# A three-stage block (experts, attention, experts) on one core: the products of zeros on TensorE moved and added to, and the order of the work of four engines changed

**Profile.** One profiled execution on the slowest core, in us unless ns is written; L12 is line 12 of the kernel. 1 busy time (PEld: TensorE's weight loads), 2 busy tenths in 40 slices (PEclk: granted clock), 3 DMA queues, 4 the chain that ended last, 5 costly groups with the idle time before them and its releaser, 6 DMA issues.

```text
span 168.6 us, 2482 instructions
## 1 busy us (share of the span) xinstructions
PE 147.1 (87%) x576; PEld 83.3 (49%) x576; DVE 136.7 (81%) x558; ACT 120.3 (71%) x303; POOL 103.0 (61%) x183
## 2 busy tenths in 40 slices
PE   0899999999798477199999997999999999999970
PEld 0445545353343233054845664786777845463320
DVE  1738999999999998997899999988354199998981
ACT  2225978968589654983999579967998568967650
POOL 1322998999897639755544055044308249898784
PEclk9999999999999789858999999999999999999997
DMA  4940000000000000000000000000000000011021
GB/s 87 361 178 2 0 0 0 4 6 0 0 0 0 0 0 0 2 0 0 4 0 2 0 0 0 0 4 0 2 0 4 0 0 2 2 62 64 2 91 31
DMA packets 2464, 3.83 MB, mean 23 GB/s; under 512 B 273, under 2 KB 1297, under 8 KB 2450
## 3 DMA queue, kind: packets, MB, share of 16 engines
q1 hardware_dynamic: 1872, 2.76, 4.8%
q10 hardware_dynamic: 578, 0.92, 1.6%
HBM read 2.64 MB, written 1.05 MB: 22 GB/s over the span
## 4 chain that ended last, share of the span: by engine, by line
PE 51%; DVE 23%; ACT 11%; POOL 7%; issue 4%; DMA 2%; POOLq 0%; SPq 0%; DVEq 0%; ACTq 0%
DVE acc L693 10%; PE bank L372 7%; PE bank L279 7%; PE bank L362 6%; PE bank L298 5%; PE bank L310 5%; PE bank L311 4%; PE bank L260 3%; DVE stats_a L576 2%; PE bank L351 2%; DMA cons<-in_consts 2%; PE bank L237 2%; PE bank L352 2%; POOL pair L1637 2%; POOL psum L1643 2%
## 5 line engine op out<-in xcount | busy, mean ns | idle before, releaser
L1280 ACT ACTIVATE prod<-bank,gate 128x128 f32<-128x128 f32 x128 | 36.4, 371 | 9.6 <-PE bank L298 6.9
L279 PE MATMUL bank<-wexpf,xnT 128*128 128x512 f32 x64 | 33.7, 608 | 1.6 <-DVE acc L693 1.5
L693 DVE SCALAR_TENSOR_TENSOR acc<-bank,gate,acc 128x128 f32<-128x128 f32 x96 | 33.0, 344 | 1.6
L298 PE MATMUL bank<-wexpf,xnT 128*128 128x512 f32 x64 | 32.3, 595 | 0.0
L1637 POOL TENSOR_TENSOR pair<-prod 128x256 f32<-128x256 f32 x32 | 23.3, 733 | 3.8 <-ACT prod L1280 3.8
L1593 POOL TENSOR_TENSOR rstd_a<-veps_a,mhalf 128x4 f32<-128x4 f32 x12 | 13.2, 1102 | 11.6 <-DVE veps_a L748 6.2
L372 PEld LDWEIGHTS bank<-watt,kf 128*128 128x128 f32 x128 | 15.9, 192 | 3.6 <-issue 3.2
L298 PEld LDWEIGHTS bank<-wexpf,xnT 128*128 128x128 f32 x64 | 11.5, 190 | 12.3 <-issue 11.3
L362 PE MATMUL bank<-xk,watt 128*128 128x512 f32 x32 | 16.7, 605 | 0.8 <-ACT rl L1356 0.8
L1673 POOL TENSOR_TENSOR X<-rkv,xs 128x512 f32<-128x512 f32 x4 | 5.4, 1348 | 19.6 <-DVE rkv L836 19.6
L1254 ACT ACTIVATE xn<-X,shift_m,rstd_m 128x128 f32<-128x128 f32 x32 | 14.6, 491 | 2.8 <-POOL shift_m L1612 2.8
(11 more groups left out here) (126 smaller groups left out, 314.2 us busy)
## 6 DMA issues: line engine op xcount, KB each, us to landing
watt<-in_w_att SPq DMA_DIRECT2D x1, 832.0 KB, 8.4
y_out<-X SPq DMA_DIRECT2D x3, 256.0 KB, 2.3
X<-in_x_in ACTq DMA_DIRECT2D x2, 256.0 KB, 7.0
wexp<-in_w_exp SPq DMA_DIRECT2D x1, 256.0 KB, 4.4
wexp<-in_w_exp ACTq DMA_DIRECT2D x1, 256.0 KB, 4.5
X<-in_x_in SPq DMA_DIRECT2D x1, 256.0 KB, 5.3
y_out<-X SPq DMA_DIRECT2D x4, 64.0 KB, 1.6
X<-in_x_in ACTq DMA_DIRECT2D x1, 128.0 KB, 4.0
```

Of the source, the lines that this page charges most:

```text
L279: pe.matmul(expert_banks(f, b, t)[0][:, :], slot(xnT, b, t * C, C), wexpf[:, 0:HALF * C], start=True, stop=True).then_inc(m["lo"], 1)
L298: pe.matmul(expert_banks(f, b, t)[1][:, :], slot(xnT, b, t * C, C), wexpf[:, HALF * C:E * C], start=True, stop=True).then_inc(m["hi"], 1)
L693: dve.scalar_tensor_tensor(mine, expert_banks(f, b, t)[0][:, e * C:(e + 1) * C], gates_of(gate, b)[:, t * E + e:t * E + e + 1], mine if e ...
L1280: i = act.activation(prod[:, o:o + C], expert_banks(f, b, t)[1][:, e * C:(e + 1) * C], ACT.Copy, scale=gates_of(gate, b)[:, t * E + HALF + ...
```

**Timings so far.**

| | us |
|---|---|
| median of 3 runs (lowest, highest) | 170.41 (169.28, 173.3) |
| the profiled execution, its own time | 170.43 |
| its span in the trace | 168.6 |
| busy: TensorE / VectorE / ScalarE / GpSimd | 147.1 / 136.7 / 120.3 / 103.0 |
| share of the last chain: TensorE / VectorE / ScalarE / GpSimd | 51% / 23% / 11% / 7% |

**Task.**

```python
def moe(x):                                   # 8 experts, the 2 best for each token
    gates = softmax(x @ Wg + bg)
    topk_gates, idx = top_k(gates, 2); topk_gates /= sum(topk_gates)
    expert_out = einsum('nd,edo->neo', x, We) + be
    return sum(expert_out[idx] * topk_gates)

def att(x):
    x = ln(x, ln0); h = ln(x, ln1); xx = time_shift(h)
    k, v, sr = (mix(h, xx, tm) @ W.T for ...)  # sr through a sigmoid
    x = x + (sr * wkv(w, time_first, k, v)) @ Wo.T
    h2 = ln(x, ln2); xx2 = time_shift(h2)
    kf = relu(mix(h2, xx2, cmk) @ Wfk.T) ** 2
    return x + sigmoid(mix(h2, xx2, cmr) @ Wfr.T) * (kf @ Wfv.T)
```

**Patch.**

`warm_up` is called first in TensorE's list instead of behind the first expert stage. A new `keep_clock(bank, n)` multiplies zeros, `n` products of 128 columns; it is called with 3 ahead of `att_r(0)`, with 3 ahead of `att_k(1)`, and with 12 behind `att_v(1)`, where it first waits for the sums of tile 2 of the last sequence. The calls in the lists of all four engines stand in a new order; no other call is added or taken away. At the start `fold_exp` comes behind the transposes, and `make_decay` behind `moe_nm(0, 0)`; two expert products of the last sequence come behind `att_hT(1, ...)`, and `att_hT(2, ...)` behind `att_r(1)`. The diff, cut (TensorE's list up to the second expert stage, then parts of the lists of VectorE, ScalarE and GpSimd):

```diff
--- before.py
+++ after.py
@@ -222,6 +222,14 @@
                 for _ in range(WARM_UP):
                     pe.matmul(ps_o[:, :], zeros[:, 0:C], zeros[:, :], start=True, stop=True)
 
+            def keep_clock(bank, n):
+
+
+                if bank is ps_lo:
+                    pe.wait_ge(moe[0]["combine"][TILES - 2], HALF * BATCHES)
+                for _ in range(n):
+                    pe.matmul(bank[:, 0:C], zeros[:, 0:C], zeros[:, 0:C], start=True, stop=True)
+
             def fold_gate():
 
                 pe.wait_ge(s_con, 16)
@@ -374,45 +382,46 @@
                 mm.then_inc(a["kv"], 1)
 
             pe.wait_ge(s_pres, 6)
-            fold_gate()
+            warm_up()
             fold_bias(0)
             fold_bias(1)
-            fold_exp(0)
+            fold_gate()
             moe_transpose(0, 0, 0)
             moe_transpose(0, 0, 1)
             moe_transpose(0, 0, 2)
             moe_transpose(0, 0, 3)
+            fold_exp(0)
+            moe_logits(0, 0)
             fold_exp(1)
-            moe_logits(0, 0)
-            moe_hi(0, 0, 0)
             moe_transpose(0, 1, 0)
-            moe_lo(0, 0, 0)
             moe_transpose(0, 1, 1)
             moe_transpose(0, 1, 2)
             moe_transpose(0, 1, 3)
+            moe_lo(0, 0, 0)
             moe_lo(0, 0, 1)
+            moe_logits(0, 1)
+            moe_hi(0, 0, 0)
+            moe_transpose(0, 2, 0)
             moe_hi(0, 0, 1)
-            moe_logits(0, 1)
             moe_lo(0, 0, 2)
+            moe_transpose(0, 2, 1)
             moe_hi(0, 0, 2)
-            moe_transpose(0, 2, 0)
-            moe_transpose(0, 2, 1)
             moe_transpose(0, 2, 2)
+            moe_lo(0, 0, 3)
             moe_hi(0, 0, 3)
-            moe_lo(0, 0, 3)
+            moe_hi(0, 1, 0)
             moe_transpose(0, 2, 3)
             moe_lo(0, 1, 0)
-            moe_hi(0, 1, 0)
+            moe_hi(0, 1, 1)
             moe_logits(0, 2)
             moe_lo(0, 1, 1)
-            moe_hi(0, 1, 1)
+            moe_hi(0, 1, 2)
             moe_transpose(0, 3, 0)
+            moe_transpose(0, 3, 1)
             moe_lo(0, 1, 2)
-            moe_hi(0, 1, 2)
-            moe_transpose(0, 3, 1)
             moe_transpose(0, 3, 2)
+            moe_transpose(0, 3, 3)
             moe_hi(0, 1, 3)
-            moe_transpose(0, 3, 3)
             moe_lo(0, 1, 3)
             moe_hi(0, 2, 0)
             moe_lo(0, 2, 0)
@@ -422,90 +431,92 @@
             moe_hi(0, 2, 2)
             moe_lo(0, 2, 2)
             moe_hi(0, 2, 3)
-            moe_lo(0, 2, 3)
-            moe_hi(0, 3, 0)
             att_hT(0, 0)
-            moe_lo(0, 3, 0)
             att_hT(0, 1)
             att_hT(0, 2)
             att_hT(0, 3)
+            moe_lo(0, 2, 3)
+            att_k(0)
+            moe_lo(0, 3, 0)
             moe_lo(0, 3, 1)
-            att_k(0)
+            moe_hi(0, 3, 0)
+            att_v(0)
+            moe_hi(0, 3, 1)
             moe_lo(0, 3, 2)
-            moe_hi(0, 3, 1)
-            att_v(0)
-            moe_hi(0, 3, 2)
-            moe_hi(0, 3, 3)
             moe_lo(0, 3, 3)
-            warm_up()
+            keep_clock(ps_o, 3)
+            att_r(0)
             att_hT(1, 0)
-            att_r(0)
             att_hT(1, 1)
             att_hT(1, 2)
             att_hT(1, 3)
+            moe_hi(0, 3, 2)
+            moe_hi(0, 3, 3)
+            keep_clock(ps_o, 3)
             att_k(1)
             att_o(0)
             att_v(1)
-            att_hT(2, 0)
-            att_hT(2, 1)
+            keep_clock(ps_lo, 12)
             att_h2T(0, 0)
             att_h2T(0, 1)
-            att_hT(2, 2)
-            att_hT(2, 3)
             att_h2T(0, 2)
             att_h2T(0, 3)
             att_r(1)
+            att_hT(2, 0)
+            att_kf(0, 0)
+            att_hT(2, 1)
+            att_hT(2, 2)
+            att_hT(2, 3)
+            att_r2(0)
             att_k(2)
-            att_kf(0, 0)
-            att_r2(0)
             att_kf(0, 1)
             att_kv(0, 0)
             att_o(1)
             att_kf(0, 2)
             att_v(2)
+            att_kv(0, 1)
             att_kf(0, 3)
-            att_kv(0, 1)
             att_hT(3, 0)
+            att_r(2)
             att_kv(0, 2)
-            att_r(2)
             att_h2T(1, 0)
+            att_hT(3, 1)
             att_h2T(1, 1)
-            att_hT(3, 1)
             att_hT(3, 2)
             att_hT(3, 3)
             att_h2T(1, 2)
             att_h2T(1, 3)
             att_kv(0, 3)
             att_k(3)
+            att_kf(1, 0)
             att_r2(1)
-            att_kf(1, 0)
+            att_kf(1, 1)
             att_o(2)
-            att_kf(1, 1)
             att_v(3)
             att_kf(1, 2)
             att_kv(1, 0)
             att_kf(1, 3)
+            att_kv(1, 1)
             att_r(3)
             att_h2T(2, 0)
+            moe_transpose(1, 0, 0)
             att_h2T(2, 1)
             att_h2T(2, 2)
             att_h2T(2, 3)
-            att_kv(1, 1)
             att_kv(1, 2)
+            moe_transpose(1, 0, 1)
             att_kv(1, 3)
-            moe_transpose(1, 0, 0)
-            moe_transpose(1, 0, 1)
...
@@ -847,8 +858,8 @@
             moe_stats(0, 0, 3)
             moe_aggr(0, 0)
             moe_veps(0, 0)
+            moe_nm(0, 0)
             make_decay()
-            moe_nm(0, 0)
             moe_stats(0, 1, 0)
             moe_stats(0, 1, 1)
             moe_stats(0, 1, 2)
@@ -856,17 +867,19 @@
             moe_aggr(0, 1)
             moe_stats(0, 2, 0)
             moe_veps(0, 1)
-            fold_gate_add()
-            fold_exp_add(0)
             moe_nm(0, 1)
             moe_stats(0, 2, 1)
             moe_stats(0, 2, 2)
+            fold_gate_add()
             moe_stats(0, 2, 3)
-            fold_exp_add(1)
+            moe_stats(0, 3, 0)
+            moe_aggr(0, 2)
+            fold_exp_add(0)
             gate_max(0, 0)
             gate_sub(0, 0)
-            moe_aggr(0, 2)
             moe_veps(0, 2)
+            moe_stats(0, 3, 1)
+            moe_stats(0, 3, 2)
             gate_top(0, 0)
             gate_sum(0, 0)
             gate_never(0, 0)
@@ -875,206 +888,204 @@
             moe_nm(0, 2)
             gate_chosen(0, 0)
             gate_out(0, 0)
...
+            att_veps3(0)
+            moe_combine(0, 3, 3, 0)
+            att_stats2(2, 2)
             att_stats(3, 1)
-            att_aggr3(0)
+            att_stats2(2, 3)
+            moe_combine(0, 3, 3, 1)
+            att_aggr2(2)
+            moe_combine(0, 3, 3, 2)
+            att_nm3(0)
+            att_nm2(2)
             moe_combine(0, 3, 3, 3)
-            att_nm2(2)
-            att_veps3(0)
+            att_veps2(2)
+            att_ev(1)
+            att_sumB(1)
+            att_e2v(1)
             att_stats(3, 2)
-            att_e2v(1)
             att_stats(3, 3)
-            att_nm3(0)
-            att_ev(1)
+            att_sumA(1)
...
-            moe_scale(0, 2, 3)
             att_n1(0, 0)
             att_n1(0, 1)
             att_n1(0, 2)
             att_n1(0, 3)
             att_h1(0)
+            moe_scale(0, 2, 2)
             att_n2(1, 0)
             att_n2(1, 1)
             att_n2(1, 2)
+            att_n2(1, 3)
+            moe_scale(0, 2, 3)
+            att_relu_q(0)
+            att_relu_z(0)
+            att_exp_d(0)
             moe_scale(0, 3, 0)
-            att_n2(1, 3)
-            moe_scale(0, 3, 1)
-            att_relu_q(0)
-            att_exp_d(0)
-            att_relu_z(0)
             att_exp_z(0)
-            moe_scale(0, 3, 2)
             att_n1(1, 0)
-            att_n2(2, 0)
-            att_n2(2, 1)
             att_n1(1, 1)
             att_n1(1, 2)
             att_n1(1, 3)
-            att_n2(2, 2)
+            moe_scale(0, 3, 1)
+            moe_scale(0, 3, 2)
             att_h1(1)
             att_tanh(0)
+            att_n2(2, 0)
+            att_n2(2, 1)
+            att_n2(2, 2)
             att_n2(2, 3)
             moe_scale(0, 3, 3)
             att_relu_z(1)
-            att_exp_z(1)
             att_relu_q(1)
             att_exp_d(1)
+            att_exp_z(1)
+            att_n3(0, 0)
+            att_n3(0, 1)
+            att_n3(0, 2)
+            att_n3(0, 3)
+            att_h2(0)
+            att_a2(0)
             att_n1(2, 0)
             att_n1(2, 1)
...
@@ -1690,82 +1701,82 @@
             moe_pair(0, 0, 0)
             moe_pair(0, 0, 1)
             moe_psum(0, 0, 0)
+            moe_psum(0, 0, 1)
+            moe_out(0, 0, 0)
             moe_pair(0, 0, 2)
-            moe_out(0, 0, 0)
+            moe_out(0, 0, 1)
+            moe_psum(0, 0, 2)
             moe_pow(0, 3)
             moe_pair(0, 0, 3)
-            moe_psum(0, 0, 1)
+            moe_out(0, 0, 2)
+            moe_psum(0, 0, 3)
             moe_shift(0, 3)
-            moe_out(0, 0, 1)
-            moe_psum(0, 0, 2)
-            moe_psum(0, 0, 3)
+            moe_out(0, 0, 3)
             moe_pair(0, 1, 0)
-            moe_out(0, 0, 2)
-            moe_out(0, 0, 3)
```

(259 more changed lines are left out.)

240 lines of the change are left out of this document (92 added, 148 removed).

**After the run.** Run time went down by 1.4%.

| | before | after |
|---|---|---|
| median, us (lowest to highest) | 169.84 (169.01 to 173.3, 4 runs) | 167.27 (167.05 to 167.52, 4 runs) |
| ratio after / before, 95% interval | | 0.9857 (0.981 to 0.9905) |
| span of the profiled execution, us | 168.6 | 165.3 |
| TensorE busy, us (matmuls) | 147.1 (576) | 153.0 (612) |

The change makes the kernel 1.4% faster. TensorE does each float32 product as two matmuls: the 18 products of keep_clock are the 36 matmuls more. The next fence is from the page of the changed kernel: TensorE's busy line, the clock in 40 slices, and the chain that ended last by engine.

A forecast was written before the change was run, and what follows sets the result against it. It took a mixed path: VectorE almost always busy up to 52 us, TensorE from 80 us, all engines waiting in turn between. 170.4 - 2 (start) - 3 (middle) = 165.4 us; predicted 165.5, range 161.5 to 170 us.

The forecast's parts named there:

- the likeliest case: Whole kernel: 165.5 us, with faster by over 2% at 0.62, within 2% at 0.28, slower at 0.10.
- the order: Calls of all four engines: the new order by itself counted as nothing, with a wide error either way.
- the clock at att_r(0): Middle: two line 310 pairs at 1.72 us would take 0.86 at full clock; att_r(0) loses 1.7 us on the chain.
- the warm-up at the start: Start: slow time falls before the constants arrive; about 1.9 us from line 237, up to 1 from the first fold.
- the middle: Attention stage: 4.0 us lost at half clock behind two pauses; 3 us counted as won if the clock holds.
- The clock at att_r(1): Middle: att_r(1) loses 1.7 us to two half-speed pairs; transposes around att_r(0) and att_r(1) about 0.6 more.
- The start term: Start: VectorE, with 1.26 us of work in 4 us from 8 on, can take up some 2 us of gain.
- The pauses ahead of att_r(0) and of the transposes: Middle: behind pauses of 2.67 and 4.08 us the granted clock is at half; zeros fill much of both.
- what is won up to 80 us reaches the end: From 80 us: TensorE has no gaps, so what is won before it reaches the end.
- The way to the other side: Ahead of att_h2T(0): twelve products and new order hold up TensorE, clock drops anyway; 172 to 174 us; slower, 0.10.

**Why the prediction held, and which of its steps failed.**

The time fell as forecast, and 167.27 us lies in the range of 161.5 to 170; the likeliest case, 165.5 us, was 1.8 us too low. Three of its terms missed: the order, counted as nothing, the clock at att_r(0), and the warm-up at the start. They missed in opposite ways, so that the sum came as near as it did is in part luck.

**The main cause of the outcome is the new order.** The prediction counted the order by itself as nothing. That was its largest miss. The new order with no product of zeros took 167.92 us (166.53 to 169.51) where the kernel before took 172.1 us (170.63 to 172.62) on that chip, and the changed kernel takes 167.3. Split by stretch, between the profiled executions before and after: 2.51 us are won before att_k(0) starts, 2.04 us between att_k(0) and att_r(0), then 0.49 us are lost up to att_r(1), 0.76 us up to att_v(2), and 0.20 us behind it. That is 3.10 of the 3.3 us of the two spans. The prediction had 2 us for the start and 3 for the middle; the start gave 2.5, some 2 of it by the order as the traces without a warm-up have it, and the middle, from att_k(0) to att_v(2), 0.8. The early front isn't enough by itself: with the new order up to 62 us and the old one behind, att_r(0) was as early as in the changed kernel (52.97 us), and the kernel took 171.67 us, ratio 0.9968 (0.989 to 1.0045) to the one before. And the order isn't the only way: the zeros in the old order took 168.2 us.

**The 2.04 us are a matter of place in an in-order list.** Before, att_r(0) stood behind a transpose of the next sequence. This is VectorE, GpSimd and ScalarE in the kernel before (timeline):

```profile
54.53 0.68 DVE L784 TENSOR_TENSOR ww<-bank,ww 128x512 f32<-128x512 f32 x1
...
55.86 0.48 POOL L1612 TENSOR_TENSOR shift_a<-nmean_a,rstd_a 128x4 f32<-128x4 f32 x1
...
56.37 0.49 ACT L1293 ACTIVATE n<-X,shift_a,rstd_a 128x128 f32<-128x128 f32 x1 [1.91 <-POOL shift_a L1612]
```

What att_r(0) needs was there at 55.21 us (54.53 + 0.68), but the norm that the transpose ahead of it waits for ended at 56.86, and att_r(0) started at 57.25 us, at half clock. In the new order it stands ahead of the transposes and starts right behind its input. With that one call moved in the old order, it started 10.63 us behind att_k(0) instead of 12.52, behind a pause of 1.03 instead of 2.67 us, at full clock; so the pause that cost the clock was one of order. The Trainium skill says in Trainium Architecture — The Big Picture, section Inside one NeuronCore, that each engine has its own instruction stream and meets the others only at semaphores; these numbers agree, as the wait of a call that isn't needed yet holds the one behind it.

**Why the clock at att_r(0) was worth little.** The prediction took 1.7 us for it, from the chain of before. The pairs did get faster, 0.86 for 1.71 us, but the way from att_r(0) to att_r(1) took 16.73 us after and 16.24 before. VectorE was busy for all of the 14 us from 56 on, where it had been busy for 13.10, and the chain from 57.5 to 69.3 us is its own. With the call moved alone in the old order this stretch even grew to 17.50 us, and the kernel took 169.95 us, ratio 0.9985 (0.9931 to 1.0039): no gain shown. The step that failed: a slow product on the old chain was taken at full price, while the second engine, 0.9 us of idle time away, takes its place once it is fast.

**The clock at att_r(1) was priced rightly in the traces, but the changed kernel got a part of it.** The prediction counted 1.7 us and something for the transposes. Between att_r(1) and att_v(2) the new order took 13.37 us without keep_clock, with both pairs slow, 12.27 us as changed, with one slow, and 10.84 us without the warm-up, with none: 2.5 us in all, of which 1.1 came. The old order with the new zeros took 9.59 us where the kernel before took 11.51, and its time was 168.2 us (ratio 0.9768, 0.9688 to 0.9848). So twelve products of zeros in a pause of 4 us do hold the clock in some executions and half hold it in others. The Trainium skill says in TensorE: Matmul & The Clock Gate, section What's actually happening, that the array's clock is gated by how busy the engine has been lately. At the pauses the traces agree: behind them the clock is at 1.2 GHz (granted 0.5), where a pair takes 1.71 us, and at 2.4 GHz it takes 0.86. At the start they don't: the clock fell at 9.57 us with TensorE busy 3.98 of the 4 us from 4 on and idle for 0.26 us behind them.

**The start term was mis-sized.** The prediction gave 2 us to the warm-up: 1.9 from the bias products and up to 1 from the fold behind them. The bias products fell from 3.76 to 2.04 us. But the clock fell again at 9.57 us, the pair of the fold there took 1.92 us, and the products were at half speed until about 15.7 us. In the new order the first expert product started at 15.87 and 16.00 us in the two traces without a warm-up and at 15.27 to 15.72 us in the four with it, and att_k(0) at 42.68 and 43.74 against 41.89 to 42.50 us. That is about 1 us, as large as the scatter of the start, and it didn't reach the end: the changed kernel without its warm-up took 166.57 us (166.1 to 166.63), 0.7 us less than with it.

Where these 0.7 us come from stays open. In the traces the kernel without the warm-up has full speed at att_r(1), worth 1.4 us there, against 0.46 us lost at att_k(0). But the clock doesn't settle it: two of its executions had a mean clock of 0.971 and two of 0.996 and 0.998, at spans of 164.7, 164.7, 164.3 and 164.7 us, and two of the four executions of the changed kernel had 0.997 instead of 0.96, at 165.6 and 165.7 instead of 165.3 us. This mean also leaves out the slow time at the start that only the durations show.

**What the prediction had right.** The pauses ahead of att_r(0) and of the transposes cost the clock; what is won up to 80 us reaches the end, as all nine kernels of the traces need 77.3 to 77.6 us from att_v(2) to the last product. The way to the other side, zeros that hold up TensorE, didn't come: the pause they fill has 1.81 us left behind them. The gain is lost by order: with the old order put back behind 62 us, att_r(1) stood behind the transposes of sequence 2 and started 2.94 us later than in the changed kernel on the same chip, and the last product came 2.95 us later.

**What stays open.** About 2 us at att_k(0) come from the order of the front (42.68 and 43.74 against 45.68 and 44.73 us, all without a warm-up). In the new VectorE list the statistics of the first attention tiles stand ahead of more of the expert sums, which would do it; no run isolates that. And the changed kernel's gain can be had in another way: the old order with the new zeros and the one call moved took 167.38 us, beside 167.37 us of the changed one on the same chip. The order and the zeros are two ways to much the same gain: about 168 us with either, 167.3 with both.

**What to carry to other kernels.**

In an in-order list, look first for a critical call that stands behind one whose input is later: compare the time its own inputs were ready with the time it started. Ask this before filling a pause with idle work, since moving the call may remove the pause, and with it the fall of the clock. And price a slow instruction on the chain only up to the idle time that the next engine has in that stretch; here it was busy 13.1 of 14 us, and faster products in front of it bought nothing in that stretch. And read the speed of TensorE from the durations of like products as well as from the clock row.

**What the runs showed of the hardware.**

- The clock row can read 1.00 while products run at half speed. From 4 to 12 us in the kernel before, four matmuls of 512 columns took 3.76 us and a pair 2.08 us, where such a pair took 1.10 us from 12.36 us on.
- Steady work doesn't bring full speed at a fixed time. Without a warm-up TensorE was busy without a gap from its first product, at 4.26 to 5.08 us, to 20 us, and full speed came at about 12, 15, 16 and 18 us in the four traces.
- A warm-up doesn't settle it either. Behind 3.78 us of zeros the changed kernel was at full speed from 5.3 us on and fell to half at 9.57 us, with TensorE busy 3.98 of the 4 us from 4 on; the same start in the kernel without keep_clock stayed at half until about 13 us and was at full speed from there.
- The same code gets unlike clocks. With twelve products of zeros and 1.8 us of idle time ahead of the transposes, att_r(1) ran fully fast in the kernel without the warm-up and half slow in the one with it. Without the zeros, behind 3.6 to 4.5 us of idle time, its first pair was slow in every trace, and so it was behind zeros and 3.74 us of idle time.
